# Weight loads requested behind x, B and C in separate planes, GpSimd's third drive one product later

## The edit

SyncE waits for both halves of x before it asks for the first weight tile, and the constants and the matrix of means move from ScalarE's queue into SyncE's, behind tile 0 and tile 2. `bc_all` and the scratch tensor hold all of B and then all of C, where they held B and C of each state side by side, and the three loads of 448 KB become six of 224 KB, in the order C1, B2, B3, C2, C3, B1 (the number is the group of four states), each with its own semaphore. GpSimd makes the drive of unit 3 after the product with C of unit 1, where it made it after that of unit 0. `w_dt` (65 rows) is loaded as 64 + 1 rows, and the context (125 rows) as 112 + 13.

```diff
+EVEN = SC // 16 * 16
+B, C = range(2)
+BC_LOADS = [(C, 1), (B, 2), (B, 3), (C, 2), (C, 3), (B, 1)]
-POOL_DRIVES = {0: 3, 4: 7, 8: 11, 12: 15, 15: 19, 20: 23, 23: 27, 28: 31}
+POOL_DRIVES = {1: 3, 4: 7, 8: 11, 12: 15, 15: 19, 20: 23, 23: 27, 28: 31}
-    bc_rows = nc.dram_tensor("bc_rows", (NS, 2 * L), F32, kind="Internal").ap()
+    bc_rows = nc.dram_tensor("bc_rows", (2 * NS, L), F32, kind="Internal").ap()
-        bc_all = sb("bc_all", [P, NS, 2, L])
+        bc_all = sb("bc_all", [P, 2, NS, L])
@@ SyncE
             sp.dma_start(half(rows, 0), half(x, 0)).then_inc(x_in[0], 16)
             sp.dma_start(half(rows, 1), half(x, 1)).then_inc(x_in[1], 16)
+            sp.wait_ge(x_in[0], 16)
+            sp.wait_ge(x_in[1], 16)
             for n in range(len(USES)):
                 load_tile(n)
+                if n == 0:
+                    sp.dma_start(cst[:, :], consts).then_inc(const_in, 16)
+                if n == 2:
+                    sp.dma_start(mean_w[:, :], means).then_inc(mean_in, 16)
                 if n == NI - 1:
                     sp.dma_start(wx[:, :, :], w_x).then_inc(wx_in, 16)
                 if n == NI - 1:
-                    sp.dma_start(wdt[:, :], w_dt).then_inc(wdt_in, 16)
+                    sp.dma_start(wdt[0:R, :], w_dt[0:R, :]).then_inc(wdt_in, 16)
+                    sp.dma_start(wdt[R:R + 1, :], w_dt[R:R + 1, :]).then_inc(wdt_in, 16)
                 if n == BC_AT:
                     sp.wait_ge(bc_ready, 1)
-                    sp.dma_start(bc_rows.rearrange("n (s t) -> (n s) t", s=2), bc[R:SSM, :]).then_inc(bc_stored, 16)
+                    sp.dma_start(bc_rows, bc[R:SSM, :]).then_inc(bc_stored, 16)
                     sp.wait_ge(bc_stored, 16)
-                    for c in range(1, UPS):
-                        part = bc_rows[c * NU:(c + 1) * NU, :].rearrange("n f -> (n f)")
-                        sp.dma_start(bc_all[:, c * NU:(c + 1) * NU, :, :].rearrange("p n s t -> p (n s t)"),
-                                     part.partition_broadcast(P)).then_inc(bc_in[c - 1], 16)
+                    for k, (which, c) in enumerate(BC_LOADS):
+                        first = which * NS + c * NU
+                        part = bc_rows[first:first + NU, :].rearrange("n t -> (n t)")
+                        sp.dma_start(bc_all[:, which, c * NU:(c + 1) * NU, :].rearrange("p n t -> p (n t)"),
+                                     part.partition_broadcast(P)).then_inc(bc_in[k], 16)
                 if n == CONTEXT_AT:
-                    sp.dma_start(kv[:, :, :], ctx.rearrange("(c p) n -> p c n", p=SC)).then_inc(kv_in, 16)
+                    keys = ctx.rearrange("(c p) n -> p c n", p=SC)
+                    for a, b in ((0, EVEN), (EVEN, SC)):
+                        sp.dma_start(kv[a:b, :, :], keys[a:b, :, :]).then_inc(kv_in, 16)
@@ GpSimd, drive(q), and the product with C of unit q
-                    pool.wait_ge(bc_in[q - 1], 16)
+                    pool.wait_ge(bc_in[BC_LOADS.index((B, q))], 16)
...
-                    pool.wait_ge(bc_in[q - 1], 16)
+                    pool.wait_ge(bc_in[BC_LOADS.index((C, q))], 16)
@@ ScalarE
-            act.dma_start(cst[:, :], consts).then_inc(const_in, 16)
-            act.dma_start(mean_w[:, :], means).then_inc(mean_in, 16)
@@ VectorE, drive(q)
-                    dve.wait_ge(bc_in[q - 1], 16)
+                    dve.wait_ge(bc_in[BC_LOADS.index((B, q))], 16)
+                elif q == UPS + 1:
+                    dve.wait_ge(bc_in[BC_LOADS.index((B, 1))], 16)
```

More of the change, by code:

```diff
@@ L204, in decoder_layer @@
         bc_full, bc_copied, bc_stored = sem("bc_full"), sem("bc_copied"), sem("bc_stored")
-        bc_in = [sem(f"bc_in{c}") for c in range(1, UPS)]
+        bc_in = [sem(f"{which}{c}_in") for which, c in (("bc"[which], c) for which, c in BC_LOADS)]
         z_full, z_abs, z_exp, z_log = sem("z_full"), sem("z_abs"), sem("z_exp"), sem("z_log")
@@ L246, in by_state @@
             if q < LAST:
-                return bc_all[:, n0:n0 + NU, s, :].unsqueeze(2).to_broadcast([P, NU, ST, L])
-            return bc_all[:, n0:n0 + RUNS, s, :]
+                return bc_all[:, s, n0:n0 + NU, :].unsqueeze(2).to_broadcast([P, NU, ST, L])
+            return bc_all[:, s, n0:n0 + RUNS, :]
         def by_tile(q, pair):
@@ L461, in bc_copy @@
                 act.wait_ge(bc_full, s + 1)
-                act.copy(bc_all[:, 0:NU, s, :], YB[:, 0:NU * L].rearrange("p (n t) -> p n t", n=NU)).then_inc(bc_copied, 1)
+                act.copy(bc_all[:, s, 0:NU, :], YB[:, 0:NU * L].rearrange("p (n t) -> p n t", n=NU)).then_inc(bc_copied, 1)
             def decays(q, parts):
@@ L491, in context_mean @@
                 if c == 0:
-                    act.wait_ge(kv_in, 16)
+                    act.wait_ge(kv_in, 32)
                     act.wait_ge(dt_ready, len(DT_PARTS))
@@ L613, in broadcast @@
                 for n in range(NU):
-                    row = R + 2 * (first + n) + s
+                    row = R + s * NS + first + n
                     last = pe.matmul(o[:, n * L:(n + 1) * L], lhsT=ident[0:SSM, row:row + 1].to_broadcast([SSM, P]),
@@ L693, in _ @@
             gate_tile(1, range(0, 3))
-            pe.wait_ge(wdt_in, 16)
+            pe.wait_ge(wdt_in, 32)
             pe.wait_ge(ones_ready, 2)
@@ L991, in channels @@
         return w.reshape(NI, P, -1).transpose(1, 0, 2).reshape(P, -1)
-    rows = np.concatenate([np.arange(R), R + np.arange(2 * NS).reshape(2, NS).T.reshape(-1)])
     shared = {
@@ L997 @@
         "w_out": a["L0_attn_W_out"].T.reshape(NI, P, H),
-        "w_x": a["L0_attn_W_x"][rows].reshape(SSM, NI, P).transpose(2, 1, 0),
+        "w_x": a["L0_attn_W_x"].reshape(SSM, NI, P).transpose(2, 1, 0),
         "w_dt": np.concatenate([a["L0_attn_W_dt"].T, a["L0_attn_b_dt"].reshape(1, DI)], 0),
@@ L1001 @@
                                   channels(a["L0_attn_A_log"]), channels(a["L0_attn_D"])], 1),
-        "means": np.kron(np.ones((SSM // 2, SSM // 2)), np.eye(2)).astype(np.float32) / NS,
+        "means": np.kron(np.eye(SSM // NS), np.ones((NS, NS))).astype(np.float32) / NS,
         "w_router": a["L0_ffn_router_weight"].reshape(E, NK, P).transpose(2, 1, 0),
```

## What the kernel has to compute

```python
# x: [8, 112, 1024], one sequence per core; ctx: [8, 375, 1024]
x = x + mamba(layernorm(x))            # d_inner 2048, 16 states, conv of 4 taps
x = x + softmax(q @ ctx.T) @ ctx       # q = layernorm(x)
x = x + router(layernorm(x))           # 64 experts, top 8, bias vectors only

def mamba(hs):
    xi, gate = split(hs @ W_in.T)                  # W_in: 4096 x 1024
    xi = silu(causal_conv(xi))
    ts, B, C = split(xi @ W_x.T)                   # 64, 16 and 16 columns
    ts, B, C = rms(ts), rms(B), rms(C)
    dt = softplus(ts @ W_dt.T + b_dt)
    # for each channel d and state n, over the 112 steps:
    #   s = s * exp(dt * A[d, n]) + (dt * xi) * B[n];   y += s * C[n]
    return ((y + xi * D) * silu(gate)) @ W_out.T
```

## The kernel as it stood

| | us |
|---|---|
| time, median of 3 | 180.51 (180.09 to 183.46) |
| profiled execution: time | 180.76 |
| profiled execution: span of the slowest core (core 5) | 178.7 |
| spans of the cores | 171.7 to 178.7 |

### Profiler output for the unedited kernel

The page is one execution under the profiler, slowest core; times in us unless marked ns, Lnnn a source line. Parts: engine busy times, 40 slices in busy tenths (PEclk is TensorE's granted clock), DMA queues, the critical chain, the costliest instruction groups (busy, mean ns, idle before and its releaser), DMA issues.

```text
span 178.7 us, 3081 instructions; the slowest of 8 cores (171.7 to 178.7 us)
## 1 busy us (share of the span) xinstructions
PE 158.3 (89%) x1084; PEld 131.2 (73%) x1084; DVE 131.1 (73%) x182; ACT 115.4 (65%) x367; POOL 101.4 (57%) x69
## 2 busy tenths in 40 slices
PE   6789999999994399999797997998999888799982
PEld 6779999999994299999686993574556553457771
DVE  0335564643475956999999999999999999605663
ACT  2055333334699619999999999999999851212140
POOL 1000202102171992997998959999999899940000
PEclk9999999999999755999999999999999999999997
DMA  4999999997029999999999895974000000000003
GB/s 99 272 330 322 340 336 339 302 296 285 7 70 274 339 338 376 339 224 212 197 221 219 262 294 212 308 275 151 0 16 29 0 0 4 0 0 0 0 0 103
DMA packets 9690, 33.02 MB, mean 185 GB/s; under 512 B 1444, under 2 KB 1924, under 8 KB 9483
## 3 DMA queue, kind: packets, MB, share of 16 engines
q1 hardware_dynamic: 9292, 32.50, 59.8%
q10 hardware_dynamic: 384, 0.33, 0.8%
HBM read 32.36 MB, written 0.47 MB: 184 GB/s over the span
## 4 chain that ended last, share of the span: by engine, by line
PE 40%; DVE 21%; ACT 16%; issue 10%; POOL 8%; DMA 4%; SPq 0%; DVEq 0%; POOLq 0%; ACTq 0%
PE decay L579 16%; ACT decay L472 11%; DVE h L870 9%; PE shared L579 5%; POOL h L376 5%; PE y L562 4%; DMA rows<-x 4%; POOL drv L361 3%; DVE drv L858 3%; PE shared L653 3%; PE decay L738 3%; PE y L590 2%; PE y L749 1%; PE shared L607 1%; DVE decay L870 1%
## 5 line engine op out<-in xcount | busy, mean ns | idle before, releaser
L472 ACT ACTIVATE decay<-dt,a_neg 128x111 f32<-128x111 f32 x256 | 73.1, 339 | 2.0 <-DVE h L870 1.9
L376 POOL TENSOR_TENSOR h<-h,bc_all 128x896 f32<-128x896 f32 x31 | 64.4, 2091 | 6.6 <-DVE h L870 6.6
L870 DVE TENSOR_TENSOR_SCAN h<-decay,drv 128x896 f32<-128x896 f32 x31 | 62.1, 2012 | 4.4 <-ACT decay L472 4.3
L562 PE MATMUL y<-ident,h 128*112 128x128 f32 x240 | 31.4, 283 | 2.8 <-POOL h L376 2.8
L579 PE MATMUL shared<-xnT,wr 128*128 128x112 f32 x256 | 32.2, 283 | 0.3 <-DVE dt L826 0.3
L562 PEld LDWEIGHTS y<-ident,h 128*112 128x112 f32 x240 | 28.1, 139 | 5.7 <-POOL h L376 4.1
L579 PEld LDWEIGHTS shared<-xnT,wr 128*128 128x128 f32 x256 | 31.2, 200 | 0.6 <-DVE dt L826 0.6
L653 PE MATMUL shared<-wr,v 128*112 128x512 f32 x64 | 29.5, 594 | 2.2 <-DVE v L913 1.2
L579 PE MATMUL decay<-xnT,wr 128*128 128x112 f32 x256 | 28.8, 275 | 0.0
L579 PEld LDWEIGHTS decay<-xnT,wr 128*128 128x128 f32 x256 | 28.7, 192 | 0.0
L858 DVE TENSOR_TENSOR drv<-u,bc_all 128x896 f32<-128x896 f32 x23 | 24.6, 1072 | 2.2 <-DMA bc_all<-bc_rows 2.0
(11 more groups left out here) (134 smaller groups left out, 142.2 us busy)
## 6 DMA issues: line engine op xcount, KB each, us to landing
wr<-w_in SPq DMA_DIRECT2D x32, 512.0 KB, 13.5
wr<-w_out SPq DMA_DIRECT2D x16, 512.0 KB, 15.5
kv<-ctx SPq DMA_DIRECT2D x1, 1500.0 KB
kT<-ctx_t SPq DMA_DIRECT2D x1, 1500.0 KB, 31.2
bc_all<-bc_rows SPq DMA_DIRECT2D x3, 448.0 KB, 7.0
wx<-w_x SPq DMA_DIRECT2D x1, 768.0 KB, 16.2
wdt<-w_dt SPq DMA_DIRECT2D x1, 520.0 KB
rows<-x SPq DMA_DIRECT2D x2, 224.0 KB, 6.1
```

Source lines behind the costliest of these rows:

```text
L376: pool.tensor_tensor(hc, hc, by_state(q, 1), ALU.mult).then_inc(hc_done, 1)
L472: ins = act.activation(decay[q % DECAYS][:, r, 1:L], dt[:, tile, 1:L], ACT.Exp, scale=a_neg[:, tile, n:n + 1])
L562: return pe.matmul(o, lhsT=i, rhs=ident[0:k, 0:k], start=start, stop=stop, is_transpose=True)
L870: dve.tensor_tensor_scan(states, D[q % DECAYS][:, 0:RUNS * L], drv[:, q % DRIVES, :, :].rearrange("p r t -> p (r t)"), 0.0, ALU.mult, ALU. ...
```

## A guess before measuring

TensorE, then ScalarE, then VectorE were taken as nearly always busy from the projection of x to about unit 25, so only stalls in the head and units 2 to 4 counted: 180.5 - 1.7 - 3.5 = 175.3 us, 80% range 172.3 to 178.8.

## On the chip

Change in run time: -1.2%.

| | before | after |
|---|---|---|
| time, median of 20 runs each, us | 181.14 | 178.94 |
| ratio of after to before | | 0.988, 95% interval [0.986, 0.990] |
| profiled execution: time / span of the slowest core, us | 180.76 / 178.7 (core 5) | 178.86 / 177.1 (core 4) |
| spans of the cores, us | 171.7 to 178.7 | 173.9 to 177.1 |

The kernel is faster by 1.2%, where 2.9% was forecast, and 178.94 lies just outside the range of 172.3 to 178.8. The slowest core gained 1.6 us of span, and the fastest lost 2.2.

What follows compares the result with a forecast made beforehand.

Steps and rivals of the forecast that it cites:

- The head: Start of the kernel, up to the first projections: x alone in the queues lands at about 4.5 us, winning 1.7 us.
- The rival named: Start of x projections: first weight tiles land after 11.1 us, TensorE starves, 181.5 us; no chance of its own given.
- a second condition: Loads of B and C: six loads with packets half as long bring B2 and B3 back no sooner.
- The middle: Units 1 to 4: with C1 first and drive 3 behind unit 1's product, scan 4 starts 3.5 us sooner.
- It is kept to the end: After scan 4: three engines stay busy to the end of the scans, so the 3.5 us gain is kept.
- The row splits: Loads of 65 and 125 rows: said to be on no wait that binds; no gain counted.
- The sum: Whole kernel: 180.5 us less 1.7 and 3.5 us gives 175.3 us.

## Review

### Why the prediction came out as it did

**The measured outcome.** The change made the kernel 2.2 us faster (181.1 to 178.9) because B and C in order of need and GpSimd's later drive 3 win about 4.6 us, and SyncE's wait for x gives about 2.4 us of it back. Without the wait and all else kept it took 177.0 us (ratio to before 0.975, where the whole change has 0.988); with the wait and the constants' move alone, on the kernel before, 182.7 us (1.011).

**The head: wrong, and in sign.** The prediction counted 1.7 us won: TensorE would no longer wait for the normalized x, and the first weight tile, asked for 3 us later, would land in time. For x the time was right: it landed by 4.4 us on the slowest core (4.5 forecast), and the transposes ran at 7.2 us instead of 9.8. The reason given, that x is late "because the weights share the queues", was mostly not: with the constants asked for behind the first weight tile and no wait at all, the second half of x landed at 4.5 us in the mean of the cores; with the wait, but the constants in front, at 5.7; with the constants in front and no wait at 6.7.

The step that failed is the supply of weights behind the wait: the first tile "should land near 8.5 to 9, in time for the first projection at 9.3", and after it tiles come faster than TensorE takes them, "512 KB at about 335 GB/s" (which is 1.56 us, not 1.5). On the slowest core the first tile landed 5.6 us after its request, at 10.1 us, and another core had it as late. On the other six it came at 7.8 to 9.0 us, but the second followed it by 1.7 to 3.0 us, against the 1.8 that TensorE takes. From 8 to 16 us the queues of the slowest core carried 185 to 328 GB/s, where 512 KB per 1.79 us is 293. So with no stock TensorE ran dry: the x projections took 30.2 to 31.2 us on the eight cores, 28.6 before. I took 335 GB/s from the slices behind the start, and read the steady 1.79 us per tile as if it needed no stock; before, on core 5, the first four tiles landed 1.7 to 2.6 us ahead of their use. A head without the wait is not safe either, only safer: over all the profiled executions the x projections took more than 29 us on 8 of 40 cores without the wait, and on 22 of 24 with it.

The slowest core lost time through the clock as well: behind a wait of 2.06 us TensorE ran at 0.50 of full speed between 12 and 14 us, 12 passes in 2 us against 20. The Trainium skill, TensorE: Matmul & The Clock Gate, section "HAM oscillation — how this bites in real kernels", describes this pair, a wait for a load and a cold start behind it; the trace agrees. It does not come every time: with the wait and the constants' move alone, on the kernel before, two cores waited 1.9 and 2.0 us for a tile, and their clock stayed at 1.00.

The rival named, that "the projection starves at its start", is what happened, though the first tile landed at 10.1 and not after 11.1; it was tied to a second condition (B and C no sooner) that did not hold.

**The middle: right in mechanism, and close in size.** Forecast were 3.5 us at scan 4, because the product with C of unit 1 would no longer stand behind drive 3's wait for the last load. From the end of the W_x product to scan 4 the slowest core took 25.6 us before and 22.0 after, 3.6 less (23.1 and 21.3 in the mean of the cores); ScalarE's wait for the step sizes of part 2 went from 4.7 to 0.2 us. With drive 3 moved alone the kernel took 179.3 us (ratio to before 0.986), with the loads changed alone 179.6 (0.991), with both and the old head 176.4 (0.975): both parts carry it. In the kernel's time that is 4.6 us, more than the 3.5 forecast. The old chain also had cost clock: on the slowest core TensorE, idle from 55.8 to 58.3 us and again before 62.5, ran at 0.50 from 62 to 70 us; on the slowest core of the kernel after it stayed at 1.00 there, on four of the others it still fell for a while. Where the surplus comes from was not tried; the clock may be part of it.

**It is kept to the end: right.** From scan 4 to scan 30, the last but one, it took 75.6 us before and 75.3 after.

**The row splits** of `w_dt` and of the context were said to be on no binding wait; they were not tried apart from the rest, but in the trace of the kernel before no engine waits for either load on any core.

**The sum.** 180.5 - 1.7 - 3.5 = 175.3. With the measured +1.9 of the head and -3.6 of the middle on the profiled executions it is 178.8, and 178.94 was measured. The range missed it by 0.1 us, because it treated the head as a gain of uncertain size, not of uncertain sign.

### What to carry to other kernels

Holding back prefetches to let a small critical load through costs the stock they would have built: count the us from the request to the landing of the first one and the supply of the leanest stretch, not of the mean, against what the consumer takes. Ahead of a stage that takes 293 GB/s of some 300, three microseconds of empty queues are not made up, and a consumer left dry can lose its clock as well. First see which transfer it is that delays the critical one: here it was the constants asked for beside it more than the weights behind it, and an x that came 2 us sooner won nothing by itself (0.975 of the time before with and without). In an in-order engine a job that may wait for a load belongs behind the job that others wait for, and one broadcast load is best cut into the parts that are needed at different times.

### What the runs showed of the hardware that I had not expected

- Asked for with the queues empty, the first 512 KB landed 3.7 to 5.6 us after the request on the eight cores of the kernel after; on the slowest the DMA moved 0 GB/s from 4 to 6 us, with the request at 4.50.
- x and the constants in flight together delayed x from 3.4-4.7 us to 4.0-5.7 us (first halves on the eight cores, SyncE waiting in both), though they came from two engines' queues.
- The length of one gap does not settle whether the clock falls: behind 2.06 us on core 4 of the kernel after, and 1.7 us on core 7 of the kernel without the wait, it fell to about 0.50; behind 1.9 and 2.0 us on cores 2 and 7 of the kernel before with only the wait and the constants' move, and 0.8 us on core 0 of the kernel after, it stayed at 1.00.
